# Layer 1 of a gated two-layer block: VectorE's spike counts, statistics and normalising cut into steps that lie between row maxima

## The edit

The count is cut into its five comparisons, each with a slot of its own (`COUNTS`: 0, 1.5, 3.5, 5.5 and 6.2 slots behind `COUNT_AT`), `add_spikes` goes from 3 to 8 slots behind `COUNT_AT`, the statistics of x are cut in three steps (two BN_STATS at slot 11, two at 12.5, the rest at 13.2), and `normalise` in two halves at 15 and 16.5. A tile `stats_x` of its own keeps the statistics of x apart from those of the feed-forward part, which now run in between. The work is the same; waits and signals are the same ones. `store_x` on SP follows `FIRED_AT`, so it moves 5 slots as well, behind the spreading of the denominators (`spread_den`) instead of ahead of it.

```diff
--- before.py
+++ after.py
@@ -1288,7 +1288,7 @@
             x_tok = [sb(f"x1_tok{r}", [P, TT, D], to=second) for r in range(NXT)]
             xn = sb("xn1", [P, TT, D], to=second)
             xn_f = sb("xn1_f", [P, PAIR, D], to=second)
-            stats = sb("stats1", [P, TT, 6], to=second)
+            stats, stats_x = (sb(f"stats1{n}", [P, TT, 6], to=second) for n in ("", "_x"))
             moments, moments_f = (sb(f"moments1{n}", [P, TT, 2], to=second) for n in ("", "_f"))
             var_eps, rstd = (sb(f"{n}1", [P, TT], to=second) for n in ("var_eps", "rstd"))
             var_eps_f, rstd_f = (sb(f"{n}1_f", [P, PAIR], to=second) for n in ("var_eps", "rstd"))
@@ -1332,7 +1332,8 @@
             F_AT, UP_AT = WO_AT + 6, WO_AT + 8
             DOWN_LAG = 4
             COUNT_AT = UP_AT + 2 * (UPS - 1) + DOWN_LAG + 1
-            FIRED_AT = COUNT_AT + 3
+            COUNTS = (0, 1.5, 3.5, 5.5, 6.2)
+            FIRED_AT = COUNT_AT + 8
             LAST = FIRED_AT + ROW + 1
             BACK = LAST // TURN
 
@@ -1720,16 +1721,29 @@
                             dve.wait_ge(s, 32 * TOP_K * g)
                     if g > 0:
                         dve.wait_ge(normed.sem, normed.at(g - 1))
-                    moments_of(x_tok[g % NXT], TT, moments, var_eps, var_done)
-
-                def normalise():
+                    for k in range(2):
+                        V.bn_stats(stats_x[:, k, :], x_tok[g % NXT][:, k, :])
+
+                def more_moments_x():
+                    for k in range(2, TT):
+                        V.bn_stats(stats_x[:, k, :], x_tok[g % NXT][:, k, :])
+
+                def last_moments_x():
+                    dve.drain()
+                    for k in range(TT):
+                        V.bn_aggr(moments[:, k, :], stats_x[:, k, :])
+                    dve.drain()
+                    V.tensor_scalar(var_eps[:, :], moments[:, :, 1], EPS, None, ALU.add).then_inc(var_done.sem, 1)
+
+                def normalise(half):
                     dve.wait_ge(rsqrt.sem, rsqrt.at(g))
                     if g > 0:
                         front.wait_full(dve, (g - 1, "x1"))
-                    for tt in range(TT):
+                    for tt in (2 * half, 2 * half + 1):
                         ins = V.tensor_scalar(xn[:, tt, :], x_tok[g % NXT][:, tt, :], moments[:, tt, 0:1], rstd[:, tt:tt + 1],
                                               ALU.subtract, ALU.mult)
-                    ins.then_inc(normed.sem, 1)
+                    if half == 1:
+                        ins.then_inc(normed.sem, 1)
 
                 def low_x(dt):
                     dve.wait_ge(x_high.sem, x_high.at(g, dt))
@@ -1819,15 +1833,18 @@
                     V.tensor_tensor(hid_lo[:, i % 2, :], hid[:, i % 2, :], hid_hi[:, i % 2, :], ALU.subtract) \
                      .then_inc(hid_low.sem, 1)
 
-                def count(n):
-
-                    dve.wait_ge(down_done.sem, down_done.at(n, UPS - 1))
-                    V.tensor_scalar(spikes[:, :], acc[:, :], LEAST_DRIVE[0] * (SW * SF), None, ALU.is_ge)
-                    for least in LEAST_DRIVE[1:]:
+                def count(n, k):
+
+                    least = LEAST_DRIVE[k] * (SW * SF)
+                    if k == 0:
+                        dve.wait_ge(down_done.sem, down_done.at(n, UPS - 1))
+                        V.tensor_scalar(spikes[:, :], acc[:, :], least, None, ALU.is_ge)
+                    else:
                         dve.drain()
-                        ins = V.scalar_tensor_tensor(out=spikes[:, :], in0=acc[:, :], scalar=least * (SW * SF),
+                        ins = V.scalar_tensor_tensor(out=spikes[:, :], in0=acc[:, :], scalar=least,
                                                      in1=spikes[:, :], op0=ALU.is_ge, op1=ALU.add)
-                    ins.then_inc(counted.sem, 1)
+                        if k == STEPS - 1:
+                            ins.then_inc(counted.sem, 1)
 
                 def add_spikes(n):
                     dve.wait_ge(counted.sem, counted.at(n))
@@ -1835,7 +1852,8 @@
                                            scalar=step_of[:, 3:4], in1=x_of(n), op0=ALU.mult, op1=ALU.add) \
                      .then_inc(fired.sem, 1)
 
-                steps = ([(NORM_X, moments_x), (NORM_X + 4, normalise)]
+                steps = ([(NORM_X, moments_x), (NORM_X + 1.5, more_moments_x), (NORM_X + 2.2, last_moments_x),
+                          (NORM_X + 4, normalise, 0), (NORM_X + 5.5, normalise, 1)]
                          + [(FRONT[f"k{m}"] + 2, low_qk, m, 0) for m in range(2)]
                          + [(FRONT[f"x{dt}"] + 1, low_x, dt) for dt in range(DT)]
                          + [(FRONT[f"q{m}"] + 1.5, low_qk, m, 2) for m in range(2)]
@@ -1847,7 +1865,8 @@
                                  (WO_AT + 1 + late, moments_of_f, n), (WO_AT + 3.5 + late, normalise_f, n),
                                  (F_AT + 1.5 + late, low_f, n)]
                               + [(UP_AT + 2 * i + 3 + late, low_hid, n, i) for i in range(UPS)]
-                              + [(COUNT_AT + late, count, n), (FIRED_AT + late, add_spikes, n)])
+                              + [(COUNT_AT + at + late, count, n, k) for k, at in enumerate(COUNTS)]
+                              + [(FIRED_AT + late, add_spikes, n)])
                 return steps
 
             @block.vector
```

## What the kernel has to compute

```python
x = x + tanh(g_ffn[0]) * L0_ffn(layernorm(x))          # layer 0, experts
# layer 1
q, k, v = heads(layernorm(x) @ wq + bq), heads(ctx @ wk + bk), heads(ctx @ wv + bv)
x = x + tanh(g_xattn[1]) * (softmax(q k^T / 4) v @ wo + bo)
h = relu(layernorm(x) @ W_fc.T) ** 2
y = h @ W_proj.T
mem = 0                                                # 5 steps
    reset = mem > 1
    mem = 0.9 * mem + y - reset
    spikes += mem > 1
x = x + tanh(g_ffn[1]) * spikes / 5
```

## The kernel as it stood

| what | value |
|---|---|
| median of 3 runs | 1361.82 us (1358.32 to 1365.49) |
| the profiled execution | 1366.52 us, its span 1364.7 us |
| layer 1, from about | 655 us to the end |
| one full turn of layer 1 | about 72 us |
| busy: PE, DVE, ACT, POOL | 75%, 63%, 47%, 45% of the span |
| mean granted clock of PE | 0.874 of full speed |

### Its profile

The page is one execution under the profiler, slowest core; times in us unless marked ns, Lnnn a source line. Parts: engine busy times, 40 slices in busy tenths (PEclk is TensorE's granted clock), DMA queues, the critical chain, the costliest instruction groups (busy, mean ns, idle before and its releaser), DMA issues.

```text
span 1364.7 us, 26468 instructions
## 1 busy us (share of the span) xinstructions
PE 1028.3 (75%) x8597; PEld 704.6 (52%) x8597; DVE 855.7 (63%) x1982; ACT 640.8 (47%) x1128; POOL 616.7 (45%) x844
## 2 busy tenths in 40 slices
PE   4997889886408889889132777888878788888875
PEld 2665556555208878778010334444545454555553
DVE  3775666665635666866434565777677776777444
ACT  2433233333416666666110454655656565655742
POOL 0157778778852212111666876563828282000000
PEclk9999999897758999999565768898989899898987
DMA  8343454322238888886645665464646363121000
GB/s 304 138 170 143 165 206 158 125 103 102 116 133 253 284 287 280 259 274 206 212 82 95 106 131 88 108 106 98 116 100 103 90 96 68 37 68 42 25 25 16
DMA packets 127731, 188.25 MB, mean 138 GB/s; under 512 B 21872, under 2 KB 101360, under 8 KB 127088
## 3 DMA queue, kind: packets, MB, share of 16 engines
q1 hardware_dynamic: 93040, 133.06, 30.4%
q0 software_dynamic: 34560, 53.50, 17.8%
HBM read 98.15 MB, written 75.24 MB: 127 GB/s over the span
## 4 chain that ended last, share of the span: by engine, by line
PE 21%; DVE 10%; POOL 8%; issue 5%; DMA 3%; SPq 2%; ACT 2%; DVEq 1%; ACTq 0%; POOLq 0%
PE bank L347 11%; POOL x_tok L1869 6%; PE bank L1589 5%; DVE row_max L1764 3%; DVE spikes L1828 2%; PE bank L1545 2%; PE bank L1503 1%; DMA inverse<-den_mid 1%; SPq L1413 1%; POOL prob L1899 1%; PE bank L1526 1%; DMA x_tok<-ys,y_row 1%; DVE stats L1701 1%; ACT hid L1667 1%; DVE xn_f L1807 1%
## 5 line engine op out<-in xcount | busy, mean ns | idle before, releaser
L1869 POOL DMA_INDIRECT x_tok<-ys,y_row x168 | 268.1, 1596 | 53.5 <-issue 49.0
L1764 DVE TENSOR_REDUCE row_max<-bank 128x2 f32<-128x512 f32 x256 | 164.6, 685 | 77.8 <-PE bank L1503 68.2
L1643 ACT ACTIVATE prob<-bank 128x512 f32<-128x512 f32 x256 | 137.5, 589 | 83.3 <-PE bank L1526 68.8
L1006 POOL DMA_INDIRECT xs<-w_hi,slot_row x144 | 146.8, 1019 | 59.2 <-DVE slot_row L893 36.7
L1274 POOL COPY row_share<-row_tile 128x1 f32 x224 | 44.3, 244 | 192.9 <-DMA row_tile<-xs 177.6
L1503 PE MATMUL bank<-k_stack,q_stack 48*128 48x256 f16 x512 | 57.5, 306 | 96.3 <-DVE row_max L1764 87.2
L1881 POOL TENSOR_TENSOR rstd_f<-var_eps_f,minus_half 128x2 f32<-128x2 f32 x16 | 14.3, 894 | 242.2 <-DVE var_eps_f L1706 242.2
L1113 PE MATMUL bank<-ident,row_tile 128*128 128x128 f16 x896 | 62.0, 225 | 41.9 <-issue 25.6
L347 PE MATMUL bank<-xf_hi,w_hi 128*128 128x256 f16 x256 | 76.8, 300 | 20.1 <-DVE xf_lo L1813 12.1
L347 PE MATMUL bank<-xt_tile,w_routed 128*128 128x128 f16 x1344 | 89.1, 224 | 0.0
L1503 PEld LDWEIGHTS bank<-k_stack,q_stack 48*128 48x128 f16 x512 | 18.2, 97 | 137.0 <-DVE row_max L1764 101.7
(11 more groups left out here) (216 smaller groups left out, 2666.9 us busy)
## 6 DMA issues: line engine op xcount, KB each, us to landing
row_tile<-xs SPq DMA_DIRECT2D x224, 144.0 KB, 3.1
ys<-y_tile SPq DMA_DIRECT2D x56, 512.0 KB, 4.1
w_routed<-in_weights_r SPq DMA_DIRECT2D x4, 2048.0 KB
inverse<-den_mid SPq DMA_DIRECT2D x64, 128.0 KB
xs<-zeros SPq DMA_DIRECT2D x32, 144.0 KB, 3.0
ctx_t<-in_ctx SPq DMA_DIRECT2D x8, 512.0 KB
ct_mid<-ct SPq DMA_DIRECT2D x8, 512.0 KB
ct<-ct_mid SPq DMA_DIRECT2D x8, 512.0 KB, 4.1
```

The lines of the kernel that those rows point to most:

```text
L1006: nc.gpsimd.indirect_dma_start(xs[:, :], bass.IndirectOffsetOnAxis(slot_row[p][:, tt, k:k + 1], axis=0), x_whole[g % 3][:, tt, :], None) \
L1643: nc.scalar.activation(prob[:, h % NPR, :, :], seconds.bank((n, h))[:, :], ACT.Exp, scale=float(HD) ** -0.5).then_inc(seconds.reader((n, h ...
L1764: V.tensor_reduce(row_max[n % PAIR][:, :, m, j], firsts.bank((n, 2 * j + m))[:, :].rearrange("p (q k) -> p q k", q=2), AX_X, ALU.max).then ...
L1869: nc.gpsimd.indirect_dma_start(x_tok[g % NXT][:, tt, :], None, ys[:, :], bass.IndirectOffsetOnAxis(y_row[:, g * TT + tt, k:k + 1], axis=0) ...
```

## Measured

Faster: a run takes 1.2% less time than it did.

The change is faster: the median of four runs is 1345.0 us (1340.4 to 1348.8) against 1363.7 for the kernel before on the same chip, a ratio of 0.988 with a 95% interval of 0.984 to 0.992, or 16.5 us less by that ratio. The profiled execution took 1347.6 us, its span is 1344.9.

The account below looks back on a forecast made before the run. No engine is full: waits bound it, PE for DVE's count and row maxima, or POOL's rstd_f behind gather DMAs. Terms 2.7 - 5.2 - 3.5 - 8.0 - 7.5 = -21.5 us, from 1361.8 to about 1340; range 1329 to 1356.

Parts of the forecast that it names:

- An even place: Layer 1, even sequence: PE's first row-maxima wait of 3.18 us falls to 0.1, xf_lo's wait appears; PE gains 2.0 us.
- Turn 7: n = 8 and 9, no gather following: 2.0 us kept at the even place, 1.5 at the odd; -3.5 us.
- n = 10 to 14: Last sequences: row-maxima waits go and PE's clock stays up (-8.0 us, n = 10, 11); xn_f waits shrink (-7.5, n = 12 to 14).
- Turns 1 and 2: Turns paced by POOL's gather: row maxima inside the statistics delay var_eps by 1.2 and 1.5 us; +2.7 us, a loss.
- Turns 3 to 6: n = 0 to 7: POOL's path from var_eps to rstd_f limits the gain to 1.3 us a turn; -5.2 us.
- its own sign: Sign that the forecast is right: in turns 3 to 6 the full turn shrinks by about 1.3 us.
- but PE waits again for those row maxima: Odd place, turns 3 to 6: xf_lo only about 0.7 us earlier, but row maxima behind the spread denominators hold PE anyway.
- the first rival: Stall moves to the odd place, PE waits for POOL and its clock falls; four turns lose 1.2 us each; 1350, chance 0.19.
- var_eps "unchanged": Even place: var_eps, which starts POOL's path to rstd_f, ready at about 941.2 against 941.32, so not moved.
- Waits for row maxima: PE's 63.0 us of waits for DVE's row maxima fall by some 20 us.
- Moved stores: add_spikes and the store come 5 slots later; put at 0, leaving the queue ahead of the spread denominators counted as no gain.

Follow-up runs that it names:

- e3: The kernel before with only the spike count in five steps, statistics and normalising in one piece: 1324.0 us, ratio 0.974 to the kernel before.
- e5: The kernel before with the count in five steps alone, and rstd_f of the even sequence two gather DMAs earlier in POOL's queue: 1316.8 us, ratio 0.967.
- e9: The change with the normalising in one piece, statistics and count still split: 1342.0 us, ratio 0.986 to the kernel before.
- e1: The change with rstd_f of the even sequence behind 13 gather DMAs instead of 15 in POOL's queue: 1318.3 us, ratio 0.972 to the kernel before.
- e2: The change with layer 1's statistics in one piece again in turns 0 to 2: 1345.6 us, ratio 0.989 to the kernel before.
- e4: The kernel before with only the statistics and the normalising split, the spike count in one piece where it was: 1367.6 us, ratio 1.007.
- e6: The kernel before with the count in five steps alone, and rstd_f of the even sequence behind 17 gather DMAs instead of 15: 1342.6 us, ratio 0.986.
- e11: The kernel before with rstd_f two DMAs earlier and the count split, comparisons two to five behind xf_lo and the next row maxima: 1301.3 us, ratio 0.955.

## Afterwards

### Why the prediction was right, and where it was off

The measured 1345 lies within the range; 1340 was 5 us low. By its steps:

- *An even place: right.* Counted from the end of PE's product (939.16 us), the second score matmuls came at +2.94 (said: 2.95), var_eps at +4.74 (4.75) and xf_lo at +4.82 (4.95).
- *Turn 7: right.* Said 3.5 us, measured 4.2: n = 8 gave 2.4 (said 2.0), n = 9 1.8 (1.5), from one rstd_f to the next.
- *n = 10 to 14: the sum right, in part by luck.* Said 15.5 us, measured 15.8: n = 10 and 11 6.6 (8.0), n = 12 to 14 9.2 (7.5; the waits for xn_f fell by 7.4, as said). At n = 10 and 11 two errors met. Of the wait of 2.94 us 0.81 stayed, not 0.1, and up waited 0.98 us in place of 0.49, so PE's waits fell by 1.6 us at each place, not 2.8; but PE's busy time fell by 1.1 and 2.4 us, not 1.2 each, as the clock came back in part at n = 10 (up took 2.17 us in place of 2.72) and wholly at n = 11 (1.49). The clock did not come back as surely as that: the six other kernels with the same order there have the same waits of 0.81 and 0.98 us to a hundredth, and up took from 1.5 to 2.7 us at n = 10, and at n = 11 1.5 us in three of them and 2.7 in e3, e5 and e9. For n = 10, e1 first, then e2:

```profile
1195.04 0.27 PE L347 MATMUL bank<-xf_hi,w_hi 128*128 128x256 f16 x1 [0.98 <-DVE xf_lo L1827]
1195.04 1.48 PE bank L347 x12
...
1216.70 0.37 PE L347 MATMUL bank<-xf_hi,w_hi 128*128 128x256 f16 x1 [0.98 <-DVE xf_lo L1827]
1216.70 2.73 PE bank L347 x12
```

  From n = 10 to the end the seven kernels gained 11.2 to 18.4 us. By the Trainium skill's rule on micro-idles ("TensorE: Matmul & The Clock Gate", the second HAM failure mode) many short idles of PE between groups of matmuls make the clock swing between its levels; over the seven kernels it does so here, though in the one profiled execution of the change it came back.
- *Turns 1 and 2: the sign right, the size not.* Said +2.7, measured +4.8. The part on DVE is as said: from the first statistics to var_eps 3.12 and 3.33 us, against about 1.93 with the statistics whole, 1.2 and 1.4 more. The other 2.2 us are not in that step: in turn 2 the gathered rows came 49.9 us behind rstd, not 48.1. For the stretch from turn 2 to turn 3, which took 0.7 us more, the prediction has no term.
- *Turns 3 to 6: the limit right, the size not.* Said -5.2, measured -2.9, of which 2.0 came in turn 6; the turn that the text reckoned with gave 0.4 and the next one nothing, so that its own sign, a full turn shorter by about 1.3 us, is not met there. Up to xn_f at the odd place the 1.3 us came as said (32.19 us behind rstd before, 30.90 after). The failed step is "but PE waits again for those row maxima": I took the spread denominators for the next limit, and so let xf_lo's delay by two comparisons cost nothing and PE's clock stay up. xf_lo came 7.27 us behind xn_f (6.42 before), up waited 1.89 us for it (1.10 before), the clock fell while up ran, and from xn_f to the next rstd it took 40.78 us in place of 39.90: 0.9 of the 1.3 us were gone; the wait for the spread denominators disappeared. This is the first rival's mechanism, at a third of its price. The chain of waits shows the new limit: up in the change, then the DMA that held the kernel before, then up of the same turn in e2.

```profile
983.15 2.04 PE bank L347 x12
...
985.15 3.74 DMA inverse<-den_mid
...
979.88 1.48 PE bank L347 x12
```

  e2, whose order in turns 3 to 6 is that of the change, parts the delay from the clock. There xf_lo came as late (7.63 us behind xn_f), but the clock had fallen and was back before up, and from xn_f to the next rstd it took 39.86 us, as before: it is the fall of the clock on up that cost the 0.9 us. e2's turn is no shorter for it (71.8 us), as rstd_f came 1.0 us later behind rstd; why was not tried. Here the Trainium skill's rule on micro-idles and the trace of the change agree: at the odd places of turns 3 to 6 up took 2.0 to 2.7 us, and about 1.5 before.
- *var_eps "unchanged": a true sentence and a missed chance.* It had moved by two opposite amounts: earlier by the count, later by the split statistics, 2.9 us each. Since var_eps starts the path that the same text calls the limit, the two halves of the change should have been costed apart. e3 and e4 are these halves: ratios 0.974 and 1.007.
- *Waits for row maxima:* said to fall by 20, fell by 21.4; but those for xf_lo rose by 17.7.
- *Moved stores: not tried by themselves.* The wait for the spread denominators does not go with them: 13.5 us in six waits before, 8.6 in e3 with the stores moved, 3.6 in e4 with the stores in their old place, 0.2 with the change.

### What to carry to other kernels

When a change moves several things at one place, cost each of them alone against the path that sets the end: here the count alone gave 36 us, the statistics alone cost 9, and both together gave 16.5. What feeds the limiting queue goes first, ahead of what merely spares another engine a wait, and a small operation that others wait for should not stand behind DMA issues in a queue. Before cutting up a piece of work, try it whole behind all that others wait for sooner.

### What was not expected of the hardware

- Two places in POOL's queue, 3.7 us of DMA issue, were worth 3.6 us a turn in e6 and 4.8 in e1: in the change the stop at the odd place also took PE's clock from 1.00 to about 0.8, on the up that follows. In e6 the clock fell as well (to 0.76), but during a longer stop (5.38 us), and up behind it took 1.5 us.
- The waits at a place do not by themselves tell what the clock does there. In e11 PE waited 2.13 and 0.20 us ahead of up at the even places of turns 4 to 6, each time the same; up took 1.47 us in turns 4 and 5 and 2.71 us, as at the lower level (1.2 GHz), in turn 6. With the change the waits are 1.51 and 2.32 us in turn 4, up took 2.72 us and the window there shows 0.69. At n = 10 the same waits stand ahead of an up of 1.5 us in e1 and of 2.7 us in e2. What else decides was not tried.
- With the statistics split, the gathered rows of turn 2 came late: from the end of POOL's last DMA issue to the first statistics it took 3.2 to 5.5 us in the four kernels with split statistics there, and 2.3 to 3.2 us in the ten with whole ones. What the rows meet on the way was not tried.
